# Style stage of a two-layer attention block: the next batch's projections in slots 0 to 8 instead of 0 to 13, and the input's low parts made one at a time in slots 11 and 12

## The chip, the cores and the metric

The kernel runs on one core of a Trainium2 chip. The metric is the device time of one execution in microseconds (us). The kernel before was timed in three runs: 2044.12 us median (2039.33 to 2047.39). The rows below come from one profiled execution, which took 2046.52 us; its span, from the first to the last instruction of the trace, is 2044.7 us.

## The reference, cut to what matters

The program computes a transformer layer (self-attention, cross-attention, MLP) on x of shape (8, 256, 512), and then a second attention, the style stage, which is all that the change touches. The style stage works on each of 8 batches with c = 256 channels, 16 heads of d = 16, and 512 positions:

```python
q = einsum('oc,bct->bot', Wq, x) + bq      # projections
k = einsum('oc,bct->bot', Wk, kv) + bk
v = einsum('oc,bct->bot', Wv, kv) + bv
attn = softmax(where(kv_mask, (q * scale) k, -inf))
mean = attn v ;  ex2 = attn (v * v)
std  = sqrt(relu(ex2 - mean * mean))
out  = (instance_norm(x, mask) * std + mean) * mask
```

## The kernel before, in words

The function `style_phase` (line 1148) writes the program of each engine by hand; the engines meet only at semaphores. Each engine runs its list of steps b = -1, 0, ..., 7, and each step has 16 slots s = 0 to 15. Step -1 ("pre") only prepares batch 0; step 7 ("last") prepares nothing. In step b

- the tensor engine (PE) recomputes the scores of batch b less their row maximum (`rescore_pair`, L1931, two per slot) into one PSUM tile `ps_s`. ScalarE (ACT) takes the exponential (`exp_pair`, L1581, two per slot). As `ps_s` exists once, a rescore waits for the exponential before it. PE weighs the values of the slot before the last (`weigh`, L1950: once with the values, `ps_m`, once with ones for the softmax sum, `ps_d`).
- PE also makes the first scores of batch b+1, six slots ahead of their place (`score_pair`, L1907, two per slot), into the two halves of `ps_a`, and VectorE (DVE) takes their maxima (`maxima`, L1703). Each use of a half of `ps_a` is a turn; a turn starts when the turn before the last was read.
- After slots 5 and 13 the maxima are turned around (`turn_max`, L1918, in slots 6 and 14), copied by ACT, split by DVE, and written by the SyncE queue (SP) to DRAM and from there into `q_stack` (`place_max`). Slot 8 and slot 0 of the next step wait for them.
- `EXTRAS` says at the end of which slot PE projects: halves q0, q1, k0, k1 (`project`, L1875: six matmuls) and v0, v1 (`project_v`, L1888: twelve shorter ones). After a q or k half ACT rounds it (`round_qk`, L1568), DVE makes its low part (`split_qk`, L1679), and SP writes both to DRAM (`write_rows`) and back in another layout into `q_stack` and `k_stack` (`place_rows`, L1336). These stand in ACT's and DVE's order at the end of the slot, before the slot's other late work. q1 and k1 are wanted at slot 14, v0 and v1 at slot 2 of the next step.
- The input `xc` of batch b+2 is loaded at the start of the step, rounded by GpSimd (POOL) when the last projection of the step has been made (`round_xc`, L1482), and its low part `xc_lo` is made by DVE (`split_xc`, L1665) at slot 15, with `key_mask` behind it. The next q0 needs `xc_lo`.
- Late work of batch b-1 and of finished head groups lies between: `copy_den` on ACT in slots 1, 5, 9 and 13 (L1588; it waits for the slot's last weighing and stands ahead of the slot's second exponential), `rough_recip` after that exponential (L1592, L1594), `sums` at slot 4 (L1602), `square_mean` at slot 7, `root` at slot 11 (L1612: the square root between two table loads); `copy_raw`, `refine`, `make_moments` (L1753) and `finish` on DVE; `keep_x`, `instance_stats`, `put_together` (L1531, L1534) and `square_v` on POOL; `move_moments`, `store` and `load_final` on SP.

The matmuls of `project` use a high and a low part of both factors (three products). PE repeats steps in a hardware loop that begins with an odd step, so it branches back before steps 3 and 5.

Of the kernel before, what the change touches and what calls it, by code (L numbers as in the profile page):

```python
# [25 lines left out]
def counted_to(engine, value):  # L26

    return value if isinstance(value, int) else engine.to_reg(value)
# [1119 lines left out]
def style_phase(nc, x_in, context, keep, out, wq, wk, wv, b_stack, minus_lo, bv):  # L1148
# [17 lines left out]
    MOVES = 2  # L1166


    EXTRAS = {0: ("q0",), 1: ("k0",), 8: ("q1",), 9: ("k1",), 11: ("v0",), 13: ("v1",)}
    MAXES = {6: 1, 14: 0}  # L1170

    def has_scores(s, kind):
        return kind == "mid" or (s < LAG) == (kind == "last")
# [4 lines left out]
    def extras_of(s, kind):  # L1178
        return EXTRAS.get(s, ()) if kind != "last" else ()

# [20 lines left out]
    with ExitStack() as ctx:  # L1201
# [98 lines left out]
        with nc.Block() as block:  # L1300

            @block.sync
            def _(sp):
# [49 lines left out]
                def place_max(b, par, half):  # L1353

                    n = b + 1 - half
                    p = par if half else 1 - par
                    n_written = counted_to(sp, DMA * (2 * n + half + 1))
                    n_max_made = counted_to(sp, 2 * n + half + 1)
                    n_placed = counted_to(sp, 2 * DMA * n)
                    sp.wait_ge(ident_made, 1)  # L1360
                    sp.wait_ge(max_made, n_max_made)
                    if not (isinstance(n, int) and n < 1):
                        sp.wait_ge(max_placed[half], n_placed)
                    sp.dma_start(max_rows[half], max_row[:, :].bitcast(F32)).then_inc(max_written, DMA)
                    sp.wait_ge(max_written, n_written)
                    for e in range(2):
                        row = 64 * e + K_SCORE
                        sp.dma_start(q_stack[row:row + 2, p, 4 * half:4 * half + 4, :].bitcast(F32),
                                     max_rows[half, HT * e:HT * e + HT, :].rearrange("(j l) t -> l j t", l=2)
                                     ).then_inc(max_placed[half], DMA)  # L1370

                def move_moments(b, par, g):
                    n_moments_made = counted_to(sp, GROUPS * b + g + 1)
                    sp.wait_ge(ident_made, 1)
                    sp.wait_ge(moments_made, n_moments_made)
                    for l, dst in enumerate((mean, second)):
                        row = 64 * (g % 2)
                        sp.dma_start(dst[row:row + 64, par, g // 2, :], moments[l::2, g % 2, :]
                                     ).then_inc(moments_moved[g % 2], DMA)
# [32 lines left out]
                def step(b, par, first=False, tail=0):  # L1412
                    pre = isinstance(b, int) and b < 0
                    if tail < 1:
                        n_xc_lo_made = counted_to(sp, 2 * (b + 2))
                        n_key_made = counted_to(sp, b + 2)
                        sp.wait_ge(ident_made, 1)
                        sp.wait_ge(xc_lo_made, n_xc_lo_made)
                        sp.wait_ge(key_made, n_key_made)
                        load_xc(b + 2)  # L1420
                    if not (pre or first):
                        move_moments(b - 1, 1 - par, 2)
                    if tail < 2:
                        for kind in range(2):
                            write_rows(b, 0, kind)
                        place_mask(b, par)
                        if tail < 1:
                            load_keep(b + 2)
                        for kind in range(2):
                            place_rows(b, par, 0, kind)  # L1430
                    if not (pre or first):
                        move_moments(b - 1, 1 - par, 3)
                    if not pre:
                        place_max(b, par, 1)
                        move_moments(b, par, 0)
                    if tail < 2:
                        for kind in range(2):
                            write_rows(b, 1, kind)
                        for kind in range(2):
                            place_rows(b, par, 1, kind)  # L1440
                    if not pre:
                        move_moments(b, par, 1)
                    if tail < 2:
                        place_max(b, par, 0)
                    if not (pre or first):
                        store(b - 1)
                        sp.wait_ge(stored, DMA * b)
                        load_final(b)
# [15 lines left out]
            def _(pool):  # L1464
# [63 lines left out]
                def put_together(b, par):  # L1528
                    pool.wait_ge(x_normed, CT * (b + 1))
                    pool.wait_ge(rooted, b + 1)  # L1530
                    nc.gpsimd.tensor_tensor(xf[:, :, :], xf[:, :, :], work[:, :, :], ALU.mult  # L1531
                                            ).then_inc(styled, 1)
                    pool.wait_ge(styled, b + 1)
                    nc.gpsimd.tensor_tensor(xf[:, :, :], xf[:, :, :], mean[:, par, :, :], ALU.add  # L1534
                                            ).then_inc(shifted, 1)

                def step(b, par, first=False, second=False, tail=0):
                    if not first:
                        keep_x(b - 1, second)
                        instance_stats(b - 1)  # L1540
                        put_together(b - 1, 1 - par)
                    if tail < 2:
                        square_v(b + 1, 1 - par)
                    if tail < 1:
                        round_xc(b + 2)

                round_xc(0, True)
                step(-1, 1, first=True)
# [110 lines left out]

            @block.vector  # L1660
            def _(dve):
                def split_xc(b):
                    for i in range(2):
                        dve.wait_ge(xc_hi_made, 2 * b + i + 1)
                        nc.vector.tensor_tensor(xc_lo[:, i, :, :], xc[:, i, :, :],  # L1665
                                                xc_hi[:, i, :, :].bitcast(F32), ALU.subtract
                                                ).then_inc(xc_lo_made, 1)
# [137 lines left out]
                def step(b, par, kind="mid", first=False, second=False, tail=0):  # L1805
                    late = kind != "pre" and not first
                    for s in range(STEPS):
                        if has_scores(s, kind):
                            maxima(b, s, 0)
                        if has_max(s, kind):  # L1810
                            split_max(b, s)
                        if s == 1 and late:
                            copy_raw(b - 1, GROUPS - 1)
                        if kind != "pre" and s in (5, 9, 13):
                            copy_raw(b, (s - 5) // 4, first)
                        if has_scores(s, kind):
                            maxima(b, s, 1)
                        if has_max(s + 1, kind):
                            double_max(b, s)
                        for key in extras_of(s, kind):  # L1820
                            if key[0] == "v":
                                bias_v_rows(b, par, key)
                            else:
                                split_qk(b, key)
                        if s == 2 and late:
                            refine(b - 1, GROUPS - 1)
                        if s == 3 and late:
                            make_moments(b - 1, GROUPS - 1)
                            recip_count(b - 1, second)
                        if kind != "pre" and s in (6, 10, 14):  # L1830
                            refine(b, (s - 6) // 4)
                        if kind != "pre" and s in (7, 11, 15):
                            make_moments(b, (s - 7) // 4, first)
                        if s == 8 and late:
                            normalise(b - 1)
                        if s == 9 and late:
                            variance(b - 1, 1 - par)
                        if s == 14 and late:
                            finish(b - 1)
                        if s == 15 and tail < 1:  # L1840
                            split_xc(b + 2)
                            key_mask(b + 2)

                step(-1, 1, "pre")
# [229 lines left out]
```

## Time and profile before

| what | value |
|---|---|
| median of 3 runs | 2044.12 us |
| profiled execution | 2046.52 us |
| its span | 2044.7 us |
| PE busy | 1652.8 us (81%) |
| DVE busy | 1221.8 us (60%) |
| ACT busy | 994.1 us (49%) |
| POOL busy | 294.4 us (14%) |
| mean granted TensorE clock | 0.911 of full |

The style stage is the last part of the span, from about 1310 us on: its pre step runs to about 1390 us, step 0 to about 1461 us, and the steps after it take some 80 us each. A row of a timeline is: start in us, duration in us, engine, line, operation, output<-input, shapes, count, and in brackets how long the engine had been idle and what ended that. Rows of one line that follow each other are merged (x2, x8), and PE's matmuls overlap a little, so the durations of merged rows may exceed the step to the next row.

### The profile page before, as it was taken

To read this page: it belongs to the slowest core of one execution; us is meant where nothing else is said; L and a number is where in the kernel's file an instruction comes from. 1 tells how busy PE (TensorE), PEld (TensorE's weight loads), DVE (VectorE), ACT (ScalarE), POOL (GpSimd) and SP (SyncE) were. 2 spreads that over 40 slices of the span, in tenths; PEclk is the share of its full clock that TensorE was granted. 3 is DMA by queue.
4 is the path that set the end of the run, shared out by engine and by line. 5 is a ranking of instruction groups with operands and counts; after the bars stand their busy time and mean duration, and the time that the engine had idled before them with its cause. 6 is when DMAs were issued, how large, how long until landed. Compare 5 with 4: busy or idle time off the path is not lost. (4 is left out here: it accounts for less than half of the span.)

```text
span 2044.7 us, 32854 instructions
## 1 busy us (share of the span) xinstructions
PE 1652.8 (81%) x11072; PEld 1125.0 (55%) x11072; DVE 1221.8 (60%) x2391; ACT 994.1 (49%) x2099; POOL 294.4 (14%) x306
## 2 busy tenths in 40 slices
PE   4688888855788888837999999558988888888984
PEld 3577777744677777727888888433322322323310
DVE  4577777744588788734222221246877877877852
ACT  2465666633566666633111111004565565565664
POOL 0001111000111111012211222100111211202102
PEclk9799999977899999968999999857999998999986
DMA  4334333333344443333000010253545454455311
GB/s 144 82 89 110 102 100 99 84 115 97 106 114 116 115 117 98 83 129 114 32 31 31 31 51 22 63 144 94 136 100 124 137 122 118 111 130 118 86 34 43
DMA packets 140668, 192.83 MB, mean 94 GB/s; under 512 B 20252, under 2 KB 73636, under 8 KB 140548
## 3 DMA queue, kind: packets, MB, share of 16 engines
q1 hardware_dynamic: 140548, 191.28, 34.7%
q8 instruction: 70, 1.15, 0.2%
q14 instruction: 50, 0.41, 0.1%
HBM read 89.56 MB, written 42.47 MB: 65 GB/s over the span
## 5 line engine op out<-in xcount | busy, mean ns | idle before, releaser
L1703 DVE TENSOR_REDUCE style_mx<-style_ps_a 128x2 f32<-128x1024 f32 x256 | 305.1, 1217 | 50.1 <-PE style_ps_a L1907 49.6
L1581 ACT ACTIVATE style_probs<-style_ps_s 128x1024 f32<-128x1024 f32 x256 | 261.1, 1020 | 136.8 <-PE style_ps_s L1931 136.7
L1033 DVE TENSOR_TENSOR mlp_g_lo<-mlp_g,mlp_g_hi 128x512 fp32r<-128x512 f32 x64 | 50.0, 782 | 271.0 <-POOL mlp_g_hi L929 271.0
L1931 PEld LDWEIGHTS style_ps_s<-style_q_stack,style_k_stack 51*128 51x128 f32 x512 | 50.9, 195 | 284.7 <-ACT style_probs L1581 244.8
L978 ACT ACTIVATE mlp_g<-mlp_ps_h,mlp_b_col 128x256 f32<-128x256 f32 x128 | 53.6, 470 | 295.0 <-PE mlp_ps_h L1093 295.0
L1931 PE MATMUL style_ps_s<-style_q_stack,style_k_stack 51*128 51x512 f32 x512 | 136.8, 531 | 67.6 <-ACT style_probs L1581 58.8
L1093 PE MATMUL mlp_ps_h<-mlp_y_hi,mlp_w_hi 128*128 128x256 f32 x512 | 145.6, 284 | 21.0 <-DVE mlp_y_lo L1027 21.0
L373 ACT ACTIVATE self_sc<-self_sc,self_neg_max 128x256 f32<-128x256 f32 x256 | 127.0, 499 | 52.1 <-DVE self_neg_max L514 51.7
L1950 PE MATMUL style_ps_m<-style_probs,style_vv 128*32 128x512 f32 x1024 | 148.2, 653 | 0.0
L1950 PE MATMUL style_ps_d<-style_probs,style_ones 128*32 128x512 f32 x1024 | 146.5, 646 | 0.0
L373 ACT ACTIVATE cross_sc<-cross_sc,cross_neg_max 128x256 f32<-128x256 f32 x256 | 127.2, 501 | 37.0 <-DVE cross_neg_max L514 36.1
L1093 PE MATMUL mlp_ps_h<-mlp_y_hi,mlp_w_lo 128*128 128x256 f32 x512 | 144.6, 282 | 0.0
L1093 PE MATMUL mlp_ps_h<-mlp_y_lo,mlp_w_hi 128*128 128x256 f32 x512 | 144.3, 282 | 0.0
L1907 PE MATMUL style_ps_a<-style_k_stack,style_q_stack 49*128 49x512 f32 x512 | 115.4, 447 | 25.8 <-DMA style_k_stack<-style_qk_rows 17.6
L514 DVE CUSTOM_DVE_ANT_0 cross_sc<-cross_sc,cross_mask_add 128x256 f32<-128x256 f32 x256 | 106.1, 469 | 9.2
L1093 PEld LDWEIGHTS mlp_ps_h<-mlp_y_hi,mlp_w_hi 128*128 128x128 f32 x512 | 98.2, 192 | 23.8 <-issue 21.4
L514 DVE CUSTOM_DVE_ANT_0 self_sc<-self_sc,self_mask_add 128x256 f32<-128x256 f32 x256 | 101.1, 450 | 9.2 <-DVE self_sc L503 0.2
L503 DVE TENSOR_TENSOR self_sc<-self_ps_s,self_mask_mul 128x1024 f32<-128x1024 f32 x64 | 77.8, 1216 | 47.4 <-PE self_ps_s L680 34.5
L615 PE MATMUL self_ps_p<-self_y_hi,self_w_hi 128*128 128x256 f32 x256 | 78.0, 305 | 32.3 <-DVE self_y_lo L459 30.5
L383 ACT ACTIVATE cross_probs_t<-cross_ps_t 128x1024 f32<-128x1024 f32 x64 | 65.3, 1020 | 77.1 <-PE cross_ps_t L692 77.1
L503 DVE TENSOR_TENSOR cross_sc<-cross_ps_s,cross_mask_mul 128x1024 f32<-128x1024 f32 x64 | 77.8, 1215 | 40.8 <-PE cross_ps_s L680 24.8
L383 ACT ACTIVATE self_probs_t<-self_ps_t 128x1024 f32<-128x1024 f32 x64 | 65.2, 1019 | 75.4 <-PE self_ps_t L692 75.2
(225 smaller groups left out, 4074.0 us busy)
## 6 DMA issues: line engine op xcount, KB each, us to landing
style_qk_rows<-style_qk_hi SPq DMA_DIRECT2D x32, 512.0 KB, 2.8
style_q_stack<-style_qk_rows SPq DMA_DIRECT2D x32, 384.0 KB, 6.4
style_k_stack<-style_qk_rows SPq DMA_DIRECT2D x32, 384.0 KB, 9.0
self_q_stack<-self_qk_hi SPq DMA_DIRECT2D x128, 64.0 KB, 2.0
self_k_stack<-self_qk_hi SPq DMA_DIRECT2D x128, 64.0 KB, 2.0
cross_q_stack<-cross_qk_hi SPq DMA_DIRECT2D x128, 64.0 KB, 2.0
cross_k_stack<-cross_qk_hi SPq DMA_DIRECT2D x128, 64.0 KB, 2.0
mlp_stage<-in_w SPq DMA_DIRECT2D x8, 1024.0 KB, 5.5
```

The lines of the kernel that those rows point to most:

```text
L373: nc.scalar.activation(sc[:, u % NS, h, t, :], sc[:, u % NS, h, t, :], ACT.Exp, bias=neg_max[:, u % NS, h, t:t + 1], scale=-1.0, accum_out ...
L383: nc.scalar.activation(probs_t[:, g % 2, 2 * (u % 2):2 * (u % 2) + 2, :, :], ps_t[:, :, :, :], ACT.Copy).then_inc(probs_made, 1)
L503: nc.vector.tensor_tensor(sc[:, s, :, :, :].rearrange("p h t k -> p h (t k)"), ps_s[:, :, :, :].rearrange("p h t k -> p h (t k)"), mask_mu ...
L514: nc.vector.tensor_tensor_reduce(out=sc[:, s, h, t, :], in0=sc[:, s, h, t, :], in1=mask_add[:, t, :], scale=-1.0, scalar=3e38, op0=ALU.add ...
L615: ins = nc.tensor.matmul(out, l_slice(lhs[a], k), r_slice(rhs[w], k), start=(n == 0), stop=(n == 3 * steps - 1))
L978: nc.scalar.activation(g[:, m % 2, i, :], ps_h[:, m % 2, i, :], ACT.Gelu_apprx_tanh, bias=b1_col[:, 2 * m + i:2 * m + i + 1]).then_inc(g_m ...
L1093: ins = nc.tensor.matmul(ps_h[:, m % 2, i, :], w[:, k, col:col + P], a[:, par, k, :], start=(n == 0), stop=(n == 3 * KT - 1))
L1581: nc.scalar.activation(probs[:, hg % 2, 2 * m:2 * m + 2, i, :], ps_s[:, :, :], ACT.Exp, scale=SCALE).then_inc(exped, 1)
L1703: nc.vector.tensor_reduce(mx[:, 2 * (m % 2) + i, m // 2 % 4::4], ps_a[:, half_of(b, key), :, :], axis=AX.X, op=ALU.max).then_inc(turn_read, 1)
L1907: ins = nc.tensor.matmul(ps_a[:, half_of(b, key), e, :], q_stack[64 * e:64 * e + K_SCORE, p, j, t * P:t * P + P], k_stack[64 * e:64 * e + ...
L1931: ins = nc.tensor.matmul(ps_s[:, e, :], k_stack[64 * e:64 * e + K_MAX, par, j, col:col + P], q_stack[64 * e:64 * e + K_MAX, par, j, :], st ...
L1950: ins = nc.tensor.matmul((ps_m, ps_d)[is_sum][2 * D * h:2 * D * h + 2 * D, :], lhs, probs[:, hg % 2, h, i, :], start=(half == 0 and i == 0 ...
```

## The change

The projections move: q0 and k0 stay in slots 0 and 1, q1 and k1 go from slots 8 and 9 to 3 and 4, v0 and v1 from slots 11 and 13 to 6 and 8. DVE makes the two low parts of the next input in slots 11 and 12, one in each, and the key row in slot 12, instead of all three in slot 15. On SP the rows of q1 and k1 are written and placed before the maxima of slot 6 and the first moments are waited for. On POOL the squares of v and the rounding of the next input come before `put_together`.

```diff
-    EXTRAS = {0: ("q0",), 1: ("k0",), 8: ("q1",), 9: ("k1",), 11: ("v0",), 13: ("v1",)}
+    EXTRAS = {0: ("q0",), 1: ("k0",), 3: ("q1",), 4: ("k1",), 6: ("v0",), 8: ("v1",)}
     MAXES = {6: 1, 14: 0}
...   (SP)
                     if not (pre or first):
                         move_moments(b - 1, 1 - par, 3)
-                    if not pre:
-                        place_max(b, par, 1)
-                        move_moments(b, par, 0)
                     if tail < 2:
                         for kind in range(2):
                             write_rows(b, 1, kind)
                         for kind in range(2):
                             place_rows(b, par, 1, kind)
                     if not pre:
+                        place_max(b, par, 1)
+                        move_moments(b, par, 0)
                         move_moments(b, par, 1)
...   (POOL)
                     if not first:
                         keep_x(b - 1, second)
                         instance_stats(b - 1)
-                        put_together(b - 1, 1 - par)
                     if tail < 2:
                         square_v(b + 1, 1 - par)
                     if tail < 1:
                         round_xc(b + 2)
+                    if not first:
+                        put_together(b - 1, 1 - par)
...   (DVE)
-                def split_xc(b):
-                    for i in range(2):
+                def split_xc(b, parts=(0, 1)):
+                    for i in parts:
...
-                        if s == 15 and tail < 1:
-                            split_xc(b + 2)
+                        if s in (11, 12) and tail < 1:
+                            split_xc(b + 2, (s - 11,))
+                        if s == 12 and tail < 1:
                             key_mask(b + 2)
```

## Rows read from the trace of the kernel before

**Rows 1.** Windows, step 4: length, busy us of PE, PEld, DVE, ACT, POOL; clock, DMA, GB/s.
```profile
1699.10:1782.00 82.90, 70.03 (x440) 24.04 (x440) 64.32 (x71) 49.41 (x62) 13.66 (x13) 0.92 0.49 123
```

**Rows 2.** Waits of PE in step 4: who waited for whom, us, times, longest.
```profile
PE style_ps_s L1931 <- ACT style_probs L1581: 6.9, 5, 2.0
PE style_ps_a L1875 <- DVE style_mx L1703: 2.5, 2, 2.3
...
PE style_ps_a L1918 <- DVE style_vv L1689: 0.4, 1, 0.4
```

**Rows 3.** Timeline of PE in step 4, and its first rescore of step 5.
```profile
1704.89 0.80 PE L1875 MATMUL style_ps_a<-style_xc_hi,style_w_hi 128*128 128x512 f32 x1 [2.30 <-DVE style_mx L1703]
...
1727.89 0.50 PE L1931 MATMUL style_ps_s<-style_q_stack,style_k_stack 51*128 51x512 f32 x2 [2.00 <-ACT style_probs L1581]
...
1728.58 1.93 PE L1950 MATMUL style_ps_d<-style_probs,style_ones 128*32 128x512 f32 x8
1732.22 0.80 PE L1931 MATMUL style_ps_s<-style_q_stack,style_k_stack 51*128 51x512 f32 x2 [1.71 <-ACT style_probs L1581]
...
1749.89 1.06 PE L1950 MATMUL style_ps_d<-style_probs,style_ones 128*32 128x512 f32 x8
...
1752.75 0.51 PE L1931 MATMUL style_ps_s<-style_q_stack,style_k_stack 51*128 51x512 f32 x2
...
1759.68 1.06 PE L1950 MATMUL style_ps_d<-style_probs,style_ones 128*32 128x512 f32 x8
...
1765.34 0.49 PE L1931 MATMUL style_ps_s<-style_q_stack,style_k_stack 51*128 51x512 f32 x2 [1.06 <-ACT style_probs L1581]
...
1769.33 1.06 PE L1950 MATMUL style_ps_d<-style_probs,style_ones 128*32 128x512 f32 x8
...
1772.03 0.49 PE L1931 MATMUL style_ps_s<-style_q_stack,style_k_stack 51*128 51x512 f32 x2
...
1781.98 0.50 PE L1931 MATMUL style_ps_s<-style_q_stack,style_k_stack 51*128 51x512 f32 x2 [2.12 <-issue]
```

**Rows 4.** Timeline of PE in step 0: slots 5, 6, and 11.
```profile
1413.49 1.07 PE L1950 MATMUL style_ps_d<-style_probs,style_ones 128*32 128x512 f32 x8
1416.19 0.50 PE L1931 MATMUL style_ps_s<-style_q_stack,style_k_stack 51*128 51x512 f32 x2 [1.63 <-ACT style_probs L1581]
...
1418.81 1.94 PE L1950 MATMUL style_ps_m<-style_probs,style_vv 128*32 128x512 f32 x8
...
1442.82 1.07 PE L1950 MATMUL style_ps_d<-style_probs,style_ones 128*32 128x512 f32 x8
...
1445.43 0.51 PE L1931 MATMUL style_ps_s<-style_q_stack,style_k_stack 51*128 51x512 f32 x2
```

**Rows 5.** Groups of ACT and DVE in step 4: busy us, mean ns.
```profile
L1568 ACT ACTIVATE style_qk_hi<-style_ps_a,style_bias 128x512 fp32r<-128x512 f32 x4 | 2.7, 687 | 7.7 <-PE style_ps_a L1875 7.7
...
L1679 DVE SCALAR_TENSOR_TENSOR style_qk_lo<-style_ps_a,style_bias,style_qk_hi 128x512 fp32r<-128x512 f32 x4 | 3.0, 751 | 6.0 <-ACT style_qk_hi L1568 6.0
```

**Rows 6.** Timeline: DVE's low parts before q0 of step 4; q0 of step 2 on PE.
```profile
1701.02 2.35 DVE L1665 TENSOR_TENSOR style_xc_lo<-style_xc,style_xc_hi 128x1024 fp32r<-128x1024 f32 x2
...
1545.45 0.50 PE L1875 MATMUL style_ps_a<-style_xc_hi,style_w_hi 128*128 128x512 f32 x1 [2.29 <-DVE style_mx L1703]
```

**Rows 7.** Timeline of PE in the pre step: q1, and the scores after k1.
```profile
1358.64 0.79 PE L1875 MATMUL style_ps_a<-style_xc_hi,style_w_hi 128*128 128x512 f32 x1 [0.34 <-DVE style_mx L1703]
...
1369.89 0.79 PE L1907 MATMUL style_ps_a<-style_k_stack,style_q_stack 49*128 49x512 f32 x2 [0.34 <-DVE style_mx L1703]
```

**Rows 8.** Timeline of POOL and DVE in slots 8, 11 and 12 of step 4.
```profile
1742.58 0.68 DVE L1753 SCALAR_TENSOR_TENSOR style_moments<-style_newton,style_raw 128x512 f32<-128x512 f32 x1
...
1763.09 2.35 POOL L1531 TENSOR_TENSOR style_xf<-style_xf,style_work 128x1024 f32<-128x1024 f32 x1 [34.03 <-ACT style_work L1612]
...
1763.28 2.72 DVE L1753 SCALAR_TENSOR_TENSOR style_moments<-style_newton,style_raw 128x512 f32<-128x512 f32 x1
```

**Rows 9.** DMA issues, 1753 to 1782: count, KB each, median us to landing.
```profile
style_k_stack<-style_qk_rows SPq DMA_DIRECT2D x2, 384.0 KB, 9.1
```

## The prediction

> **What bounds the kernel now.** The engine shares come first: PE is the busiest engine, so the style stage is read on PE. The windows by step come next: a full step lasts some 80 us (step 4 82.9), in which PE counts 70.0 busy, at a mean clock of 0.92 [rows 1]. What is left are waits, and the list of PE's waits in that step says for whom: five times for ACT's exponential, 6.9 us in all; twice for DVE's maxima, 2.5 us, nearly all of it one wait of 2.3 [rows 2]. Then the timeline of PE shows where they lie. The reader is to see that ACT makes PE wait at fixed slots: 2.00 in slot 5, behind `sums`, and 1.71 before slot 6, behind `copy_den` [rows 3]. After these two the weighing takes 1.93 where it otherwise takes 1.06 [rows 3]: the lower of TensorE's two levels (1.2 against 2.4 GHz). Not each wait brings it: before q0, 2.30 of idling is followed by a matmul of 0.80 in step 4 [rows 3], 2.29 in step 2 by one of 0.50 [rows 6].
>
> The change turns on slots 9, 11 and 13, where the same ACT work stands and PE hardly waits, because a projection lies there. From the `ps_d` weighing of a slot to the next rescore:
> - slot 9 with k1: 1749.89 to 1752.75, 2.86 us; slot 13 with v1: 1769.33 to 1772.03, 2.70 us [rows 3];
> - slot 5 of step 0, the same `copy_den` with no projection: 1413.49 to 1416.19, 2.70 us, of which 1.63 are a wait for ACT [rows 4].
> So k1 costs 0.16 there and v1 nothing. At slot 11, where v0 costs what it must: in step 0, which has no `root`, 1442.82 to 1445.43, 2.61 us, some 1.6 more than a bare weighing of about 1.0 [rows 4]. With `root`, PE waits another 1.06 after v0 and the first half of slot 12 [rows 3], so ACT ends last and v0 is hidden as well. Three of the six projections are paid for by waits that ACT makes anyway.
>
> **The change part by part.** Each matmul, activation and transfer stays; what changes is what lies beside what. The sum is for steps 1 to 6, then steps 0 and pre; step 7 projects nothing.
>
> *Slots 3 to 8.* q1 in slot 3 lies beside no ACT work: +1.6 (the price of v0 without cover; q and k halves have the same product count). k1 in slot 4: +1.6. It needs the half of `ps_a` that DVE reads in slot 4, and DVE now has `split_qk` of q1 (0.75, [rows 5]) in front of that, ahead of `make_moments` and the key count: I take +0.6, bounds 0 and 0.75. k1 doesn't hide in the 2.00 of `sums`, for `round_qk` of k1 (0.69, [rows 5]) stands on ACT ahead of `sums` and can start only when the projection has ended: `sums`, and with it PE's wait, ends 0.7 later after k1, bounds 0 and 1.0. v0 in slot 6 comes behind the 1.71 wait, not in it: +1.6. v1 in slot 8 takes the place of q1: 0. Together 1.6 + 1.6 + 0.6 + 0.7 + 1.6 = 6.1.
>
> *Slots 9 to 14.* In slot 9, k1's 0.16 goes and its `round_qk` (0.69) leaves ACT's path: -0.85. Slot 11: the end is set by `root`; 0. Slot 13: 0, but turning the maxima no longer waits for DVE's read of v1: -0.4 [rows 2]. Together -1.25. What is late next is PE itself: it now idles about 1.7 before slot 10, 2.7 in slot 12 (1.06 + 1.6) and 1.7 before slot 14.
>
> *Clock.* Three new waits of 1.7 to 2.7. A 1.63 wait in step 0 was followed by a weighing of 1.94 in place of 1.06 [rows 4], the 2.29 of step 2 by none. A slow stretch over two weighings costs 2 x 0.88 = 1.75. I take a third of it before slot 10, where ACT's own `rough_recip` hides some (0.6), three quarters in slot 12 (1.3) and over half in slot 14 (1.0): 2.9 a step, bounds 0 and 5.25.
>
> *DVE's low parts.* In slot 15 they take 2.35 [rows 6] between maxima that q0 waits for. Moved, the 2.30 before q0 goes. That pays in steps 1, 2, 4 and 6 only: before steps 3 and 5 PE itself stands 2.12 for its own issue (the loop's branch; that of step 5 is shown, [rows 3]), and DVE catches up. Where the clock fell as in step 4, 1.2 more goes (six matmuls at the lower level; estimated as two thirds of 1.75). 2 x 2.3 + 2 x 3.5 = -11.6. In slots 11 and 12 the low parts lie under `root` and the wait for it; I take 0. The second may meet `put_together` on POOL: beside its first half a `make_moments` took 2.72 for 0.68 [rows 8], so up to 2.0 on DVE, of which at most 1 a step would reach the turning in slot 14.
>
> The Trainium skill, SBUF — State Buffer, section "SBUF: two separate sides", says more sharply that a DVE operation with two SBUF inputs and a GpSimd operation exclude each other for the whole instruction. By that the split would wait out either half of `put_together`; the row agrees, and the sum would be at most 6 us higher by it.
>
> *SP and POOL.* The four row writes and four placements of q1 and k1 now stand ahead of `place_max` of slot 6, which slot 8 waits for. Placing takes 9.1 us from issue to landing [rows 9]. With k1 in slot 4 placing starts during slot 5's wait. From the end of that wait to the last weighing of slot 9 it is 1727.89 to 1749.89, 22 us [rows 3]; without slots 8 and 9 (two of some 3.3 and q1's 1.6) and with v0's 1.6, slot 8 comes some 15 us after it. So I take 0. The moments behind it have four slots. On POOL, `square_v` and `round_xc` run after slot 8 and are done before `root` releases `put_together`: 0.
>
> *Step 0* has no `sums` and no `root`: q1 +1.6, k1 +1.6, v0 0 (1.6 in either place), slot 9 -0.85, clock +1.6 (two waits); the later slot 6 no longer waits for rows, some -0.7: about +3. *Pre:* q1 and k1 move into idle time before the first scores. From q1 to the scores after k1, 1358.64 to 1369.89 [rows 7], 11.25 us hold two projections and four score turns of some 1.13 (0.79 + 0.34); the projections' 6.7 go. The low parts, 2.35, now stand between its scores instead: about -5, bounds -8 and 0.
>
> **The sum.** Per step 6.1 - 1.25 + 2.9 = 7.75, six times 46.5; less 11.6; plus 3; less 5: +33 us. The profiled execution took 2046.5, 1.8 more than its span, so 2079.5; it stands 2.4 above the median, from which the forecast is 2044.1 + 33 = 2077.
>
> **The rivals.**
> - *The waits bring no fall of the clock.* Then 6 x 4.85 = 29, less 11.6, plus 1.4, less 5: +14, 2058. For it speaks step 2's q0, against it step 0's slot 6.
> - *The maxima come late.* `place_max` of slot 6 reaches the queue behind 1.5 MB of rows. If it is held 3 us beyond slot 8, seven steps pay 3 + 1.75 each, 33 more: 2110. It decides once the rows land later than the turning plus some 6 us. For it: SP takes its list in order. Against it: the 15 us above. The Trainium skill, DMA: Bandwidth & Descriptors, section "Queues, rings and completion order", says that a DMA engine takes the descriptors of one ring in order; by that rule small maxima would wait for all rows still in flight. No row here shows the two together.
> - *The projections do find cover (faster).* Slots 5 and 6 hold 2.00 + 1.71 of waiting. If k1 and v0 were swallowed there and the clock stayed up in the second half, a step would cost 1.6 - 1.25 = 0.35: 6 x 0.35 - 11.6 - 5 = -14, 2030. It decides once a step costs under some 2.8 (16.6 / 6). For it: the waits are there. Against it: ACT's order, by which `round_qk` and `copy_den` come only after the very work that should hide them.
> - *The reordering is inert*, since something else, as the DMA, sets the pace: 2044. DMA is busy 0.49 of the step [rows 1] and PE waits for none of it there; hardly.
>
> **How the numbers follow.** The forecast's own case (2065 to 2095) has 0.64, no fall of the clock 0.16 (2050 to 2065), late maxima 0.08 (2095 to 2115), cover found 0.08, inert 0.04. Within 0.5%, which is about what a measurement of this kernel can tell from no change, is 2034 to 2054: the inert case and a small part of the second. Faster 0.08, same 0.07, slower 0.85. The range 2050 to 2100 leaves out the two rivals below and most of the late maxima.
>
> **What would show it.** Right: in steps 1 to 6, waits of PE for ACT of about 1.6 before slots 10 and 14 and over 2 in slot 12, no 2.3 before q0, some 6 us more than before from slot 3 to slot 8, more stretches at the lower clock; pre shorter by some 5. Wrong: no such waits at slots 9 and 13, a wait for `q_stack<-max_rows` at slot 8, or a step under 80 us.

## The result, and the profile after

The changed kernel takes 2090.28 us in the median of four runs (2083.54 to 2099.82); the kernel before, run beside it, 2045.76 (2039.33 to 2048.97). The ratio is 1.0225 with a 95% interval of 1.0173 to 1.0277: slower by about 45 us. The profiled execution took 2083.54 us with a span of 2081.8, the shortest of the four; against the profiled execution of before it is 37 us longer. The two traces are compared with each other, so it is these 37 us that they explain.

The page of after, costliest groups: the two rows of the exponential and of the rescore that waits for it (busy us, mean ns of one, then idle time before them and what ended most of it).
```profile
L1581 ACT ACTIVATE style_probs<-style_ps_s 128x1024 f32<-128x1024 f32 x256 | 261.3, 1021 | 171.3 <-PE style_ps_s L1932 171.2
...
L1932 PE MATMUL style_ps_s<-style_q_stack,style_k_stack 51*128 51x512 f32 x512 | 141.8, 550 | 105.5 <-ACT style_probs L1581 90.6
```
The exponentials do the same work as before. What grew is the rescore's wait for them: 90.6 us in the whole stage, against 58.8 in the same group of before. The next view says where.

Windows of after, step 4 (columns as in [rows 1]), with the step's 90.1 us in place of 82.9:
```profile
1719.90:1810.00 90.10, 74.15 (x438) 24.34 (x439) 64.47 (x71) 49.59 (x62) 13.61 (x13) 0.87 0.46 114
```
PE has the same matmuls and counts 4.1 us more busy time, at a mean granted clock of 0.87 in place of 0.92. So part of the loss is waiting and part is matmuls that last longer.

Waits of PE in that step (who waited for whom: us, times, longest), which answer [rows 2]:
```profile
PE style_ps_s L1932 <- ACT style_probs L1581: 11.7, 6, 2.9
PE style_ps_s L1932 <- DMA style_q_stack<-style_max_rows: 0.8, 1, 0.8
PE style_ps_a L1876 <- DVE style_mx L1703: 0.7, 1, 0.7
PE style_ps_a L1908 <- DVE style_mx L1703: 0.7, 1, 0.7
```
The wait for ACT went from 6.9 to 11.7 us, the 2.3 for DVE ahead of a projection are gone, and there is a new line: a wait for the placed maxima.

Timeline of PE in that step of after, which answers [rows 3] (start, us; in brackets the idle time before it and what ended it):
```profile
1723.33 0.50 PE L1876 MATMUL style_ps_a<-style_xc_hi,style_w_hi 128*128 128x512 f32 x1
...
1743.86 0.50 PE L1876 MATMUL style_ps_a<-style_xc_hi,style_w_hi 128*128 128x512 f32 x1 [0.68 <-DVE style_mx L1703]
...
1750.08 0.50 PE L1932 MATMUL style_ps_s<-style_q_stack,style_k_stack 51*128 51x512 f32 x2 [2.89 <-ACT style_probs L1581]
...
1753.73 0.80 PE L1932 MATMUL style_ps_s<-style_q_stack,style_k_stack 51*128 51x512 f32 x2 [1.69 <-ACT style_probs L1581]
...
1765.39 0.51 PE L1932 MATMUL style_ps_s<-style_q_stack,style_k_stack 51*128 51x512 f32 x2 [0.80 <-DMA style_q_stack<-style_max_rows]
...
1775.36 0.80 PE L1932 MATMUL style_ps_s<-style_q_stack,style_k_stack 51*128 51x512 f32 x2 [1.63 <-ACT style_probs L1581]
...
1776.51 1.94 PE L1951 MATMUL style_ps_m<-style_probs,style_vv 128*32 128x512 f32 x8
...
1789.72 0.79 PE L1932 MATMUL style_ps_s<-style_q_stack,style_k_stack 51*128 51x512 f32 x2 [2.92 <-ACT style_probs L1581]
...
1790.88 1.93 PE L1951 MATMUL style_ps_d<-style_probs,style_ones 128*32 128x512 f32 x8
...
1799.14 0.72 PE L1932 MATMUL style_ps_s<-style_q_stack,style_k_stack 51*128 51x512 f32 x2 [1.63 <-ACT style_probs L1581]
```
Read from the top: q0 starts without a wait; k1 waits 0.68 for DVE; the wait behind `sums` is 2.89 where it was 2.00; slot 8 waits for the maxima; and before slot 10, in slot 12 and before slot 14 there are bare waits of 1.63, 2.92 and 1.63 where k1, v0 and v1 had stood. Behind each of the last three the next rescore takes 0.72 to 0.80 in place of 0.50: each of them cost TensorE its upper level here. In [rows 3] every weighing from slot 9 on takes 1.06.

### The profile page after: what moved, and what is told of

It reads as the page before. It is cut to its first block and busy times, and to the rows that moved or that the text cites. A ratio compares the mean times of both kernels' runs of the same rounds, so it can differ in the third digit from the quotient of the medians.

```text
span 2081.8 us, 32854 instructions
## 1 busy us (share of the span) xinstructions
PE 1666.6 (80%) x11072; PEld 1126.8 (54%) x11072; DVE 1220.5 (59%) x2391; ACT 995.9 (48%) x2099; POOL 294.0 (14%) x306
## 5 line engine op out<-in xcount | busy, mean ns | idle before, releaser
L1932 PE MATMUL style_ps_s<-style_q_stack,style_k_stack 51*128 51x512 f32 x512 | 141.8, 550 | 105.5 <-ACT style_probs L1581 90.6
L1951 PE MATMUL style_ps_m<-style_probs,style_vv 128*32 128x512 f32 x1024 | 155.7, 684 | 0.0
```

The costliest lines, as they stand in the source:

```text
L1932: ins = nc.tensor.matmul(ps_s[:, e, :], k_stack[64 * e:64 * e + K_MAX, par, j, col:col + P], q_stack[64 * e:64 * e + K_MAX, par, j, :], st ...
L1951: ins = nc.tensor.matmul((ps_m, ps_d)[is_sum][2 * D * h:2 * D * h + 2 * D, :], lhs, probs[:, hg % 2, h, i, :], start=(half == 0 and i == 0 ...
```

## Where the 37 us lie

From the starts on PE's timelines the steps 1 to 6 can be cut at four points that both kernels have: the turning of the maxima in slot 14, the projection k0, the turning in slot 6, and the projection in slot 8 (q1 before, v1 after). Sums over the six steps, us:

| stretch | before | after | difference | forecast |
|---|---|---|---|---|
| slot 14 of the step ahead to k0 | 112.9 | 99.3 | -13.7 | -11.6 + 6.0 (clock, slot 14) |
| k0 to the turning in slot 6 | 130.4 | 162.3 | +31.9 | 6 x 4.5 = +27.0 |
| slot 6 to the projection in slot 8 | 70.8 | 81.5 | +10.8 | 6 x 1.6 = +9.6 |
| slot 8 to the turning in slot 14 | 164.5 | 171.0 | +6.6 | 6 x (1.9 - 1.25) = +3.9 |
| steps 1 to 6 | 478.5 | 514.1 | +35.6 | +34.9 |

The rest is -6.7 up to the first rescore of step 0 (the pre step), +7.9 from there to slot 14 of step 0, and 0.4 behind the last of these cuts. Step 4, whose lines are shown above, is the heaviest in the stretch from slot 8 to slot 14: 4.0 of the 6.6 us are its own.

## The experiments

The main theory: what was moved had been paid for by waits that ACT makes anyway, and nothing pays for it in the new places; the bare waits also cost the clock. The rivals: the maxima come late behind the rows on SP's queue; the low parts or POOL's new order cost something. All ratios are to the kernel before on the same chip.

**The changed kernel once more**, as the base for the next three.

> The changed kernel once more, beside the others of this group. Every theory: 40 to 50 us above the kernel before (ratio 1.02 to 1.025). It is the mark for the runs beside it.

2094.31 us (2090.57 to 2095.53), 1.0237 (1.0212 to 1.0262). It is slower by as much as in the first runs.

**SP's old order**: the maxima of slot 6 are placed ahead of the rows of q1 and k1 again.
```diff
+                    if not pre:
+                        place_max(b, par, 1)
+                        move_moments(b, par, 0)
                     if tail < 2:
                         for kind in range(2):
                             write_rows(b, 1, kind)
...
                     if not pre:
-                        place_max(b, par, 1)
-                        move_moments(b, par, 0)
                         move_moments(b, par, 1)
```


> The changed kernel with SP's old order: the maxima of slot 6 and the first moments before the rows of q1 and k1. Lost cover: only the waits for the maxima's transfer at slot 8 go (4.5 us in step 0, 0.6 in step 1, 0.8 in step 4 of the profile of after), so 3 to 8 us less than the changed kernel, and PE's waits of 1.6, 2.9 and 1.6 in slots 9 to 14 stay. Late maxima: if the new place of these transfers is what costs, 20 us or more go.

2084.06 us (2076.24 to 2089.63), 1.0180 (1.0150 to 1.0211): 10 us less, somewhat over the 3 to 8 expected, with intervals that just part. Its waits for the maxima over the style stage are 1.9 us, one wait at the start of step 0, which the kernel before has too (1.7); those of the base run were 9.4 and of the first profile 7.7. The step that the prediction priced at 0 costs about 10 us. It isn't the main part, as 40 us remain.

**The low parts in slot 15 again**, both in one place, with the key mask.
```diff
-                        if s in (11, 12) and tail < 1:
-                            split_xc(b + 2, (s - 11,))
-                        if s == 12 and tail < 1:
+                        if s == 15 and tail < 1:
+                            split_xc(b + 2)
                             key_mask(b + 2)
```


> The changed kernel with both low parts and the key row in slot 15 again. Lost cover: the wait of some 2.3 us before q0 comes back in steps 1, 2, 4 and 6, with or without a fall of the clock: 8 to 12 us more than the changed kernel. Rival (the single low parts beside POOL's put_together are themselves a cost): less time than the changed kernel.

2100.42 us (2094.04 to 2109.19), 1.0279 (1.0238 to 1.0319): 6 us more, with intervals that touch. In its trace the waits of the q and k projections for DVE are back at 13.6 us; the changed kernel has 4.5. By these waits this part of the change helps, as forecast; in time the gain is less than the 8 to 12 expected, and hardly clear of the noise.

**Work in the empty waits**: six constant 128x512 matmuls are added at the end of slots 9, 11 and 13 of steps 0 to 6, whose product nobody reads.
```diff
+                FILL = (9, 11, 13)
+                def fill(b, key):
+                    wait_half(b, key)
+                    for n in range(6):
+                        nc.tensor.matmul(ps_a[:, half_of(b, key), 0, :], w_hi[:, 0, 0, 0:P],
...
+                        if kind == "mid" and s in FILL:
+                            fill(b, (s + 1, "s0"))
```


> The changed kernel with six more matmuls of 128x512 (the size of one projection, some 1.4 to 1.6 us, on constants, overwritten by the next scores) at the end of slots 9, 11 and 13 of steps 0 to 6, 21 times in all: some 31 us of added work for PE. Lost cover: in 20 of 21 places PE waits for ACT anyway, so the time rises by 5 us at most, and falls by up to 15 where the clock now stays at its upper level. Rival (PE's own work sets the time there): 25 to 33 us more than the changed kernel.

2078.13 us (2075.36 to 2080.32), 1.0160 (1.0135 to 1.0184): 16 us less than the base, with more to do. Three lines of its trace: its PE line on the page, its rescore's waits over the stage, and, below, the end of slot 9 of step 4, which answers 1775.36 and 1776.51 of the timeline above.
```profile
PE 1684.1 (81%) x11198; PEld 1147.9 (55%) x11198; DVE 1222.6 (59%) x2391; ACT 996.1 (48%) x2099; POOL 296.3 (14%) x306
```
```profile
PE style_ps_s L1941 <- ACT style_probs L1581: 58.2, 39, 3.0
```
```profile
1776.90 1.66 PE L1886 MATMUL style_ps_a<-style_w_hi 128*128 128x512 f32 x6 [1.08 <-DVE style_mx L1703]
1778.49 0.50 PE L1941 MATMUL style_ps_s<-style_q_stack,style_k_stack 51*128 51x512 f32 x2
...
1779.16 1.06 PE L1960 MATMUL style_ps_m<-style_probs,style_vv 128*32 128x512 f32 x8
```
The 126 added matmuls are 21 groups of 1.66, some 35 us. PE's busy time is only 3.9 us above that of the base run, 1680.2: the other matmuls took 31 us less. The wait that had been followed by a weighing of 1.94 now holds a group of 1.66 (and 1.08 of waiting for DVE ahead of it), and the weighing takes 1.06. By the starts on PE's timelines slots 9 to 14 of the seven steps are 22 us shorter than in the base run's trace; the two profiled executions are 15 us apart. This is the plainest evidence for both halves of the main theory: the waits left behind were empty, and the fall of the clock is part of their price.

**Both v projections back** at slots 11 and 13, with the low parts in slot 15 and POOL's old order; q1 and k1 stay in slots 3 and 4.
```diff
-    EXTRAS = {0: ("q0",), 1: ("k0",), 3: ("q1",), 4: ("k1",), 6: ("v0",), 8: ("v1",)}
+    EXTRAS = {0: ("q0",), 1: ("k0",), 3: ("q1",), 4: ("k1",), 11: ("v0",), 13: ("v1",)}
...   (POOL's put_together and DVE's split_xc where they were before)
```


> The changed kernel with v0 and v1 in slots 11 and 13 again, and so with the low parts in slot 15 and POOL's old order; q1 and k1 stay in slots 3 and 4. Lost cover: v0 and v1 hide again (3.2 us a step, six steps, 1.6 in step 0) with up to 2.3 a step of clock, against some 11 us for the wait before q0 that returns: 10 to 24 us less than the changed kernel, 20 to 35 above the kernel before. Late maxima: no gain from v, so about 11 us more than the changed kernel.

2096.30 us (2089.85 to 2105.92), 1.0275 (1.0232 to 1.0317): no gain where 10 to 24 us were expected; a miss. Its waits over the style stage say why:
```profile
PE style_ps_s L1931 <- ACT style_probs L1581: 69.0, 46, 3.0
...
PE style_ps_s L1931 <- DMA style_q_stack<-style_max_rows: 16.4, 7, 6.9
PE style_ps_a L1875 <- DVE style_mx L1703: 14.6, 13, 2.3
```
The cover came back, 69.0 us of waiting for ACT in place of 90.6. But the maxima now cost 16.4 in place of 7.7, as slot 8 comes earlier without v0 in slot 6, and the low parts in slot 15 cost their 10 us again (14.6 in place of 4.5).

**ACT's sums ahead of the rounding of k1** in slot 4, all else as changed.
```diff
+                        if kind != "pre" and not first and s == 4:
+                            sums(b - 1, second)
...
-                                if s == 4:
-                                    sums(b - 1, second)
```


> The changed kernel with ACT's sums ahead of the rounding of k1 in slot 4, so that sums run while PE projects k1. If ACT's order is what keeps k1 from hiding: PE's wait in slot 5 falls from 2.9 us to some 1.3 in six steps, 8 to 10 us less than the changed kernel, up to 15 with the clock. Rival (the projection can't hide there, as DVE or PE is the bound): within 3 us of the changed kernel.

2101.46 us (2095.71 to 2112.60), 1.0291 (1.0244 to 1.0339), where 8 to 15 us less than the changed kernel were expected: a second miss, and the more telling one. Slots 5 and 8 of step 4 on PE, and SP's issues in that step:
```profile
1766.71 0.51 PE L1932 MATMUL style_ps_s<-style_q_stack,style_k_stack 51*128 51x512 f32 x2 [0.23 <-ACT style_probs L1581]
...
1785.55 0.80 PE L1932 MATMUL style_ps_s<-style_q_stack,style_k_stack 51*128 51x512 f32 x2 [4.96 <-DMA style_q_stack<-style_max_rows]
```
```profile
1769.80 0.81 SPq L1336 DMA_DIRECT2D style_q_stack<-style_qk_rows  x2
1771.66 0.79 SPq L1336 DMA_DIRECT2D style_k_stack<-style_qk_rows  x2
1773.61 0.31 SPq L1364 DMA_DIRECT2D style_max_rows<-style_max_row  x1
1782.91 0.54 SPq L1368 DMA_DIRECT2D style_q_stack<-style_max_rows  x2
```
k1 does hide under `sums` now: the wait in slot 5 is 0.23 in place of 2.89. Slot 8 gives it all back, 4.96, for the write of the maxima is issued 1.95 us after the last rows, and its copy can start only 9.3 later. Over the stage the waits for ACT fall to 74.6, and those for the maxima rise to 41.5. Whatever is gained ahead of slot 8 is lost in it as long as the maxima are queued behind the rows. That had to be tested by putting the maxima first in both kernels.

**Sums and maxima first**: the kernel just told, with SP's old order as above.

> The changed kernel with both edits at once: ACT's sums ahead of the rounding of k1, and SP's maxima of slot 6 ahead of the rows of q1 and k1. Theory now: sums first did free PE in slot 5 (wait 2.9 to 0.2 us), and gave it all back at slot 8, where PE waited 41.5 us in all for the maxima's transfer behind the rows. With the maxima first that wait is gone: 30 to 40 us less than with sums first alone, 8 to 15 less than with the maxima first alone (2084), so some 2065 to 2076. Rival (sums first costs by itself): no better than the maxima first alone.

2058.79 us (2053.13 to 2062.53), 1.0067 (1.0045 to 1.0089): 43 us less than without SP's order, which gained 10 on the changed kernel. Its waits for the maxima are 1.8 us. Against the changed kernel with SP's order (1.0180) the hiding of k1 is worth 1.1%, about 23 us, more than the 8 to 15 expected. The traces show where: slot 5 takes 5.4 us in place of 9.4 in each of steps 1 to 6, 24 us in all, for beside the wait the slow matmuls behind it are gone.

**V back and maxima first**: SP's old order on the kernel that had q1 and k1 alone moved.

> v0 and v1 back in slots 11 and 13, low parts in slot 15, and now the maxima of slot 6 ahead of the rows. Theory: with v back PE's waits for ACT fell by 22 us, but those for the maxima's transfer grew from 7.7 to 16.4 us and those for DVE ahead of q0 by 10, so nothing was left. With the maxima first 10 to 16 us less than v back alone: some 2080 to 2086. Rival (v's place doesn't matter): within 5 us of v back alone.

2060.83 us (2059.80 to 2072.02), 1.0093 (1.0057 to 1.0128): 35 us less, where 10 to 16 were expected. The list of PE's waits has none for the maxima above 2 us any more. That is over twice the 16.4 us of waits. By the starts of PE's slots the two traces are 31.5 us apart: 15.1 in slot 7, at whose end the wait stands; 6.3 in slot 8 behind it and 5.6 in slot 11 (of steps 0 and 5), where the same matmuls had run at the lower level; and 4.0 ahead of step 0, where SP's order is the same in both, so that these are not explained. Against the same order with v0 and v1 moved (1.0180), the two v projections at 11 and 13 are worth 0.9%, some 18 us, net of what the low parts in slot 15 cost. What is left, 0.9% over before, is q1 and k1 in slots 3 and 4.

**q1 alone moved, into a wait.** The kernel before, with q1 at the end of slot 5, ahead of the wait behind `copy_den`.
```diff
-    EXTRAS = {0: ("q0",), 1: ("k0",), 8: ("q1",), 9: ("k1",), 11: ("v0",), 13: ("v1",)}
+    EXTRAS = {0: ("q0",), 1: ("k0",), 5: ("q1",), 9: ("k1",), 11: ("v0",), 13: ("v1",)}
```


> The kernel before with one edit: q1 at the end of slot 5 instead of 8, where copy_den makes PE wait 1.7 us with nothing beside it. Lost cover: q1's 1.6 us go in seven steps, less some 0.7 a step for its rounding ahead of the next exponential, and a shorter stretch at the lower clock: 5 to 18 us less than the kernel before. Rival (any projection in the first half costs, through the transfers or DVE): the same time or more.

2023.39 us (2021.60 to 2031.35), 0.9920 (0.9895 to 0.9945): 21 us less than the 2044.17 of before beside it, a little over the 5 to 18 expected. A projection that was paid for in full found a wait to lie in. The waits over the stage:
```profile
PE style_ps_s L1931 <- ACT style_probs L1581: 46.2, 37, 3.2
```
It is the main theory with its sign turned, 46.2 in place of 58.8.

**The low parts early as well**, the first in slot 10 and the second behind the maxima of the next step's slot 0. POOL rounds the first part ahead of `put_together`, and each part waits only for its last reader.
```diff
+                    if tail < 1:
+                        round_xc(b + 2, parts=(0,))
...
+                        if s == 0 and kind == "mid":
+                            split_xc(b + 1, (1,))
...
-                        if s == 15 and tail < 1:
-                            split_xc(b + 2)
+                        if s == 10 and tail < 1:
+                            split_xc(b + 2, (0,))
```


> The kernel of q1 in slot 5, with the input's two low parts apart: that for q0 and q1 rounded after q1 and made in slot 10, that for k and v made in the next step's slot 0 behind the maxima (k0 needs it one slot later), the key row in slot 10. Lost cover, and the low parts as the cause of the wait before q0: 8 to 12 us less than with q1 in slot 5 alone. Rival (the low parts cost wherever they lie): no difference between the two.

2018.89 us (2018.05 to 2020.89), 0.9884 (0.9861 to 0.9907): 4.5 us less than q1 alone, below the 8 to 12 expected, with intervals that touch. The place in slot 10 makes v0 in slot 11 wait for DVE:
```profile
1742.99 0.49 PE L1895 MATMUL style_ps_a<-style_wv_hi,style_xc_hi 128*128 128x256 f32 x1 [1.68 <-DVE style_mx L1708]
```
**The same with the first low part in slot 12** (`s == 10` becomes `s == 12`).

> The kernel with q1 in slot 5 and the low parts apart, with the first low part in slot 12 instead of 10. In slot 10 it made v0 of slot 11 wait 1.7 us for DVE; under root's wait in slot 12 it should not: 0 to 6 us less, as root hides most of it. Rival (POOL's put_together blocks it in slot 12): the same or more.

2015.46 us (2008.21 to 2015.61), 0.9844 (0.9818 to 0.9870): 3 us less, again with intervals that touch. The waits of v0 and v1 for DVE fall from 12.0 to 6.1 us over the stage.

**And the wait behind `sums` filled**: the same six constant matmuls as above, at the end of slot 4 in steps 1 to 6, on top of the last kernel.
```diff
+                FILL = (4,)
...
+                        if kind == "mid" and not first and s in FILL:
+                            fill(b, (s + 1, "s0"))
```


> The same with six constant matmuls of 128x512 at the end of slot 4 of steps 1 to 6, beside sums, where PE waits 2.0 us and the clock falls in each step. If the fall is what the wait costs beyond itself: 5 to 10 us less than the kernel without them, for some 9 us of added PE work. Rival (the added work counts): 5 to 9 us more.

2005.78 us (2003.81 to 2006.36), 0.9806 (0.9787 to 0.9825), the lowest of all: about 2% under before. Six groups of 1.66 are 10 us more of PE's work, and the kernel is 10 us faster; the intervals just touch. Slot 5 of step 3 without the filling and with it:
```profile
1637.48 0.50 PE L1938 MATMUL style_ps_s<-style_q_stack,style_k_stack 51*128 51x512 f32 x2 [2.00 <-ACT style_probs L1586]
...
1638.15 1.29 PE L1957 MATMUL style_ps_d<-style_probs,style_ones 128*32 128x512 f32 x8
1639.38 0.80 PE L1882 MATMUL style_ps_a<-style_xc_hi,style_w_hi 128*128 128x512 f32 x1
...
1642.24 0.50 PE L1938 MATMUL style_ps_s<-style_q_stack,style_k_stack 51*128 51x512 f32 x2
```
```profile
1629.95 1.65 PE L1892 MATMUL style_ps_a<-style_w_hi 128*128 128x512 f32 x6
...
1633.69 0.50 PE L1947 MATMUL style_ps_s<-style_q_stack,style_k_stack 51*128 51x512 f32 x2 [0.41 <-ACT style_probs L1586]
...
1634.36 1.07 PE L1966 MATMUL style_ps_d<-style_probs,style_ones 128*32 128x512 f32 x8
1635.35 0.50 PE L1882 MATMUL style_ps_a<-style_xc_hi,style_w_hi 128*128 128x512 f32 x1
...
1637.14 0.50 PE L1947 MATMUL style_ps_s<-style_q_stack,style_k_stack 51*128 51x512 f32 x2
```
From the first rescore of slot 5 to the first of slot 6 it is 4.76 us without and 3.45 with: the wait of 2.00 had left the projection at the lower level. In step 4 no fall follows that wait without the filling, and the two kernels take the same there (4.73 us from slot 4's last `ps_d` weighing to the rescore behind the wait, in both): the filling costs nothing where it gains nothing. Over slots 4 and 5 together the steps 2, 3 and 6 are 1.3 to 1.4 us shorter, and 1, 4 and 5 equal within 0.1: 4 us lie where the filling stands. The rest of the 10 lies elsewhere: slot 0 of steps 3 and 5 is 1.5 and 1.4 shorter, and from the start of step 7 on, which has no filling, the trace is 2.3 shorter. That the filling brought these as well is not shown.

## Why the prediction was right, and where it was wrong

The forecast of slower, at 2077 in 2050 to 2100, held: 2090. Its sum of +33 stands against +37 between the profiled executions and +44.5 between the medians. The repeat of the changed kernel, at 2095.53, had the same waits for ACT (90.8) and a mean clock of 0.895 against 0.904; the runs of after spread more than those of before, and its profiled one lies at the low end.

- **Cover lost** (k1, v0 and v1 had lain beside `copy_den` and `root`): right, shown by the three bare waits above, by the filling, and by the v projections put back. The waits were forecast at 1.7, 2.7 and 1.7 and measured 1.63, 2.92 and 1.63.
- **Slots 3 to 8, +6.1 a step**: in step 4 it is 4.3 from k0 to slot 6 and 1.4 from there to slot 8, 5.8 in all; over the six steps 42.7 where 36.6 was forecast. k1's wait for DVE was 0.68 (forecast 0.6). PE's wait behind `sums` grew by 0.89 (0.7). That k1 can't hide there as long as its rounding stands ahead of `sums` on ACT is shown by the kernel that swaps the two: 2.89 became 0.23.
- **Clock, +2.9 a step from bounds of 0 and 5.25**: real, but uneven. In step 4 slots 9 to 14 show four weighings of 1.93 or 1.94 and one of 1.78 in place of 1.06, near the upper bound. Elsewhere the same waits bring less or nothing. In step 1 the rescore behind the 2.93 still takes 0.50, but the two weighings after it 1.40 and 1.80; in steps 3 and 5 no matmul behind slot 12's wait is slow:
```profile
1705.07 0.50 PE L1932 MATMUL style_ps_s<-style_q_stack,style_k_stack 51*128 51x512 f32 x2 [2.92 <-ACT style_probs L1581]
...
1705.73 1.06 PE L1951 MATMUL style_ps_d<-style_probs,style_ones 128*32 128x512 f32 x8
```
Before slot 14 the wait of 1.63 brings a fall in steps 2, 4 and 6 and none in 0, 1, 3 and 5. So of the six slots 14 in the first stretch of the table two were slow where the prediction put 1.0 on each.
- **q0's wait, -11.6 in steps 1, 2, 4 and 6 only**: the first stretch of the table is shorter by 2.1, 2.4, 3.5 and 3.5 in these, 11.5 in all, and by 1.7 and 0.4 in steps 3 and 5, where the prediction had 0. In the first four no fall of the clock in slot 14 takes part. The low parts put back gave only 6 of it between medians.
- **Pre, -5**: -6.7. **POOL's order and the split beside it, 0**: no wait of PE points there, though no run changed POOL's order alone. In steps 1, 2, 3 and 5 the low part of slot 12 began some 0.6 us before POOL's second half of `put_together` ended, and took 1.71 to 1.73 in place of 1.22: half a microsecond, where the prediction allowed up to 2.0.
- **SP's order, 0: the step that failed.** The prediction set the 9.1 us of placing [rows 9] against the 15 us from the wait in slot 5 to slot 8, and those 15 were right: 1750.08 to 1765.39, of which 0.80 are the wait. But it stopped at the landing of the rows. Behind them the maxima still need two transfers in series, a write and the copy that waits for it. SP's issues in step 4 and in step 0 of after:
```profile
1412.38 0.84 SPq L1336 DMA_DIRECT2D style_q_stack<-style_qk_rows  x2
1414.24 0.79 SPq L1336 DMA_DIRECT2D style_k_stack<-style_qk_rows  x2
1417.11 0.31 SPq L1364 DMA_DIRECT2D style_max_rows<-style_max_row  x1
1424.54 0.53 SPq L1368 DMA_DIRECT2D style_q_stack<-style_max_rows  x2
...
1750.35 0.81 SPq L1336 DMA_DIRECT2D style_q_stack<-style_qk_rows  x2
1752.21 0.79 SPq L1336 DMA_DIRECT2D style_k_stack<-style_qk_rows  x2
1757.46 0.31 SPq L1364 DMA_DIRECT2D style_max_rows<-style_max_row  x1
1763.01 0.53 SPq L1368 DMA_DIRECT2D style_q_stack<-style_max_rows  x2
```
In step 4 the copy is issued at 1763.01, 10.8 us after the last rows, and slot 8 waits 0.80 for it; so the margin was nothing, not 6 us. The write itself is not late: it is issued 2.6 us after the turning in slot 6, as before. What grew is the time from the write to its copy, 5.55 us in place of 1.79 in step 4 of before:
```profile
1735.96 0.32 SPq L1364 DMA_DIRECT2D style_max_rows<-style_max_row  x1
1737.75 0.53 SPq L1368 DMA_DIRECT2D style_q_stack<-style_max_rows  x2
```
In step 0, which has no `sums` to wait for ahead of slot 8, the write comes 2.9 us after the last rows, its copy 7.4 later, and the wait is longer; this is most of its miss (+3 forecast, +7.9 to slot 14 measured):
```profile
1427.13 0.76 PE L1932 MATMUL style_ps_s<-style_q_stack,style_k_stack 51*128 51x512 f32 x2 [4.53 <-DMA style_q_stack<-style_max_rows]
```
The transfers of the maxima, from issue to landing, before and after:
```profile
DMA to landing us min/median/max: 1.6/1.6/2.3
```
```profile
DMA to landing us min/median/max: 1.6/2.0/7.4
```
So the rival of the late maxima, which had 0.08, was partly true beside the forecast rather than instead of it: about 10 us, not 33. The Trainium skill, DMA: Bandwidth & Descriptors, section "Queues, rings and completion order", has a DMA engine take the descriptors of one ring in order; the 7.4 us of a small write behind the rows, against 1.6, agrees with it.

The first stretch of the table came out 8 us lower than forecast, in part because the clock fell in two of its slots 14 only, and the other three 9 us higher, so that the agreement of the steps' sum, 35.6 for 34.9, is in part luck.

## What to carry to other kernels

Before a piece of work is moved, ask which wait of another engine it lies in now, and whether the new place has one: here the same projection cost nothing in one slot and its full 1.6 us in another, and the wait it left stayed. A transfer that is moved behind others must be followed to the end of its own chain (here a write and a copy after the rows), and a margin that just holds turns any gain ahead of it into a wait. When an experiment that should help doesn't, look in the list of waits for the one that grew.

## What the runs showed of the hardware that was not expected

More work on TensorE made the kernel faster twice. 35 us of matmuls without use in waits of 1.6 to 2.9 us took 16 us off the changed kernel; with 10 us of them behind `sums` the last kernel was 10 us faster, of which 4 lie where they stand. In both, matmuls behind the filled waits kept their upper level.

Whether a wait brings a fall differs from step to step for the same wait: behind 2.9 us in slot 12 of the changed kernel the weighings took 1.93 in step 4 and 1.06 in step 3.

Moving q1 by three slots gave 21 us, though its matmuls take 1.6. By the starts of PE's slots over steps 0 to 6, slot 8 is 11.7 us shorter without it and slot 5 only 2.0 longer with it. Slot 6, in which both kernels do the same matmuls, is 9.5 shorter: in steps 1 to 6 it began at the lower level before (0.80 for the first rescore, as at 1732.22 in [rows 3]) and now takes 4.7 to 4.9 us in place of 5.4 to 6.8. So the clock's part of the gain is nearly as large as that of the matmuls moved. From step 7 on, where nothing was moved, the trace is 3.2 shorter as well; that part is not explained.
